# Gates of an expert layer multiplied in by ScalarE in place of GpSimd, one copy per token pair

## The chip, the cores and the metric

One core of a Trainium2 chip: TensorE (matmul), VectorE, ScalarE, GpSimd and SyncE, each with its own instruction stream, joined by semaphores. The metric is the device time of one execution in microseconds (us), lower is better.

## The reference, cut to what matters

The program is a decoder layer on x, 32 sequences of 256 tokens with 256 channels, all float32: a linear attention, an alignment with a context, and a feed-forward layer with 16384 small experts. The change is in the last part. Each token scores 64 + 64 keys per head, takes the best 8 of the sums in each of 8 heads, and so has 64 experts with a score sc each:

```python
wd = down[indices]
hmid = jnp.einsum('bnd,bnhkd->bnhk', inputs, wd)
hmid = jax.nn.sigmoid(sc) * jax.nn.gelu(hmid, approximate=False)
wu = up[indices]
return jnp.einsum('bnhk,bnhkd->bnd', hmid, wu)
```

The sigmoid of the score is the gate. Only 4096 of the experts can be chosen (64 x 64 pairs of keys).

## The kernel before, in words

Stage one (to about 230 us) is the attention and the distances of the alignment, stage two (to about 560 us) the alignment path and its result, stage three the experts; the change is in stage three, lines 848 to 1275.

Stage three gathers nothing. It takes 256 tokens at a time (a group, 32 in all) and computes the Gelu of all 4096 experts for all of them, then multiplies it by a dense matrix of coefficients, which is zero but for the chosen ones, and multiplies that by `up`. A group's work is cut into 16 quarters (the code's `NQ`; the name is the document's):

- `hidden(g, q)`, TensorE, lines 995 to 1007: the product of x and `down` for 2 x 128 experts. `gelu(g, q)`, ScalarE, lines 1103 to 1107, takes it out of PSUM.
- `hots(g, q)`, VectorE, lines 1201 to 1213: for eight token pairs (`TQ = 8`; a pair is token t of both halves of the group, with its 2 x 64 picks on the partitions) two one-hot matrices, `hot_hi` (128x1024) from the high part of the index and `hot_lo` (128x512) from the low part, by comparing with an iota.
- `gated(g, q)`, GpSimd, lines 950 to 956: `hot_lo` times the gate, in place, one instruction for the eight pairs.
- `coefs(g, q)`, TensorE, lines 1009 to 1019: hot_hi times gated hot_lo, 16 small matmuls, which gives the coefficients in PSUM.
- `coefs(g, q)`, VectorE, lines 1215 to 1223: that times the Gelu, in place in `gelh`.
- `output(g)`, TensorE, lines 1021 to 1030: 64 matmuls with `up` after the last quarter, then VectorE's layer norm (`norm` and `scale`), with the square root on ScalarE (`std`, line 1109).
- `route(g, a)`, VectorE: the top 8 and the indices of a later group, from TensorE's `score`; `gates(g, a)` is ScalarE's sigmoid, `turn_vals` and `vals_cols` transpose indices and gates.

The order of each engine is written out by hand, and each runs its own loop over the groups:

- TensorE, in quarter q of group g: `coefs(g, q)`, then `hidden(g+1, q)`; the transposes `turn_vals` after coefs 10 and `turn` after coefs 15; then the tail: `score`, `output`, `score`, `output`.
- VectorE: `hots(g, q+3)`, then `coefs(g, q)`; `norm` of the group before at q = 0, `scale` at q = 6; in TensorE's tail the two `route`.
- ScalarE: `gelu(g+1, q)` in each quarter; `vals_cols` ahead of it at q = 11, `norm_in` (the batch norm, an Identity with scale and bias per partition, line 1080) at q = 15; `std` behind it at q = 3; in the tail `raw_in` and two `gates`.
- GpSimd: `gated(g, q)`, nothing else. SyncE: the loads and stores, 256 KB each, a few per group.

`hot_hi` and `hot_lo` have four buffers, the PSUM banks of `hidden` and of `coefs` two each: `hidden(q)` waits for gelu(q-2), and TensorE's `coefs(q)` for VectorE's coefs(q-2):

```python
pe.wait_ge(gated_ready, g * NQ + (q + 1))
if later(g, 1) or q >= 2:
    pe.wait_ge(coef_ready, g * NQ + (q - 1))
```

ScalarE changes its function table (ACT_TABLE_LOAD) between Gelu, Sqrt and Sigmoid.

Of the kernel before, what the change touches and what calls it, by code (L numbers as in the profile page):

```python
# [15 lines left out]
ALU = mybir.AluOpType  # L16
ACT = mybir.ActivationFunctionType
AX = mybir.AxisListType

P = 128  # L20
# [5 lines left out]
def decoder_layer(nc, x, xT, ctx_rows_d, ctx_cols_d, wqkvT_d, bqkv_d, projT_d, projb_d, gamma_d, beta_d, wq_d,  # L26
# [19 lines left out]
    with ctx:  # L46
# [3 lines left out]
        def sem(name):  # L50
            return ctx.enter_context(nc.semaphore(name))
# [94 lines left out]
        pool_rests, dve_rests, act_rests = sem("pool_rests"), sem("dve_rests"), sem("act_rests")  # L146
# [16 lines left out]
        valsT_mm = sem("valsT_mm")  # L163
        valsT_ready = sem("valsT_ready")
        hot_ready = sem("hot_ready")
        gated_ready = sem("gated_ready")
        a_mm = sem("a_mm")
        coef_ready = sem("coef_ready")
        h_mm = sem("h_mm")
# [12 lines left out]
        def rest(eng, spare):  # L182

            eng.sem_inc(spare, 1)  # L184

        def later(b, n):

            return not (isinstance(b, int) and b < n)

        def pipeline(eng, stages, peel, unroll=2, total=NB):  # L190

            def step(i, par):
                for stage, lag in stages:
                    if lag is None:
                        stage()
                        continue
                    b = i - lag
                    if not isinstance(b, int) or 0 <= b < total:  # L200
                        stage(b, (par + lag) % 2)
            for i in range(peel):
                step(i, i % 2)
            with eng.Fori(0, (total - peel) // unroll) as j:
                for u in range(unroll):
                    step(j * unroll + (peel + u), (peel + u) % 2)
            for i in range(total, total + max(lag or 0 for _, lag in stages)):
                step(i, i % 2)
# [8 lines left out]
        with ExitStack() as st:  # L217
# [33 lines left out]
            block = st.enter_context(nc.Block())  # L251
# [295 lines left out]
        with ExitStack() as st:  # L547
# [32 lines left out]
            block = st.enter_context(nc.Block())  # L580
# [267 lines left out]
        with ExitStack() as st:  # L848
            def se(name, shape, dt=F32):
                return st.enter_context(nc.sbuf_tensor(name, shape, dt))  # L850
# [3 lines left out]
            NQ = 16  # L854
            TQ = P // NQ
            CL = 32
            BUFS = 4
# [4 lines left out]
            hot_lo = se("hot_lo", [P, BUFS, TQ, 2 * CL])  # L862
# [14 lines left out]
            valsT = se("valsT", [P, 2, 3, P])  # L877
# [18 lines left out]
            def groups(eng, step):  # L896

                for g in range(2):
                    step(g, g)
                with eng.Fori(1, GROUPS // 2 - 1) as j:  # L900
                    for par in range(2):
                        step(2 * j + par, par)
                for g in range(GROUPS - 2, GROUPS):
                    step(g, g % 2)

            def within(g, n):

                return not isinstance(g, int) or g + n < GROUPS

            block = st.enter_context(nc.Block())  # L910
# [34 lines left out]
                for par in range(2):  # L945
                    sp.wait_ge(y_out[par], 16 * GROUPS // 2)

            @block.gpsimd
            def _(pool):
                def gated(g, par, q):  # L950

                    pool.wait_ge(hot_ready, g * NQ + (q + 1))
                    rest(pool, pool_rests)
                    pool.tensor_tensor(hot_lo[:, q % BUFS], hot_lo[:, q % BUFS],  # L954
                                       valsT[:, par, 2, TQ * q:TQ * (q + 1), None].to_broadcast([P, TQ, 2 * CL]),
                                       ALU.mult).then_inc(gated_ready, 1)

                def step(g, par):
                    for q in range(NQ):
                        gated(g, par, q)  # L960
                groups(pool, step)

            @block.tensor
            def _(pe):
                def turn(g, par):
# [42 lines left out]

                def coefs(g, q):

                    pe.wait_ge(gated_ready, g * NQ + (q + 1))
                    if later(g, 1) or q >= 2:
                        pe.wait_ge(coef_ready, g * NQ + (q - 1))
                    for t in range(TQ):
                        for half in range(2):
                            rows = slice(half * P // 2, (half + 1) * P // 2)
                            mm = pe.matmul(ps_a[q % 2][rows, t * 2 * CL:(t + 1) * 2 * CL], hot_hi[:, q % BUFS, t, rows],  # L1017
                                           hot_lo[:, q % BUFS, t, :], start=True, stop=True)
                    mm.then_inc(a_mm, 1)
# [51 lines left out]
            @block.scalar  # L1071
            def _(act):
                def norm_in(g):

                    act.wait_ge(xT_mm, g + 1)
                    if later(g, 1):
                        act.wait_ge(score_mm, 2 * g)
                    rest(act, act_rests)
                    for k in range(CC):
                        last = act.activation(xnT[:, k, :, :], ps_xT[:, k, :, :], ACT.Identity,  # L1080
                                              scale=bn_scale[:, k:k + 1], bias=bn_shift[:, k:k + 1])
                    last.then_inc(xn_ready, 1)

                def raw_in(g):
                    if later(g, 1):
                        act.wait_ge(h_mm, NQ * g)
                    rest(act, act_rests)
                    act.activation(x2T[:, :, :, :], ps_xT[:, :, :, :], ACT.Copy).then_inc(x2T_ready, 1)

                def gates(g, a):  # L1090
                    act.wait_ge(sel_ready, 2 * g + (a + 1))
                    if later(g, 1):
                        act.wait_ge(valsT_mm, g)
                    rest(act, act_rests)
                    act.activation(vals[:, 2, a, :], sel[:, :, :].rearrange("p h k -> p (h k)"), ACT.Sigmoid)\  # L1095
                        .then_inc(gate_ready, 1)

                def vals_cols(g, par):
                    act.wait_ge(valsT_mm, g + 1)
                    rest(act, act_rests)  # L1100
                    act.activation(valsT[:, par], ps_vals[:, :, :], ACT.Copy).then_inc(valsT_ready, 1)

                def gelu(g, par, q):
                    act.wait_ge(h_mm, g * NQ + (q + 1))
                    rest(act, act_rests)
                    act.activation(gelh[:, par, 2 * q:2 * q + 2, :, :].rearrange("p c a t -> p c (a t)"), ps_h[q % 2],  # L1106
                                   ACT.Gelu).then_inc(gel_ready, 1)

                def std(g):
                    act.wait_ge(var3_ready, g + 1)  # L1110
                    rest(act, act_rests)
                    act.activation(sd3[:, :], mv3[:, :, 1], ACT.Sqrt, bias=eps_col[:, :]).then_inc(std3_ready, 1)  # L1112

                act.wait_ge(norm_ready, 1)
                norm_in(0)
                raw_in(0)
                for q in range(NQ):
                    act.wait_ge(dnT_mm, q + 1)
                    act.activation(dnT[:, :, 2 * q:2 * q + 2, :], ps_dn[q % 4], ACT.Copy).then_inc(dnT_ready, 1)
                gates(0, 0)  # L1120
                for q in range(NQ):
                    gelu(0, 0, q)
                gates(0, 1)
                vals_cols(0, 0)
                norm_in(1)
                raw_in(1)
                gates(1, 0)
                gates(1, 1)

                def step(g, par):  # L1130
                    for q in range(NQ):
                        if q == 11 and within(g, 1):
                            vals_cols(g + 1, 1 - par)
                        if q == NQ - 1 and within(g, 2):
                            norm_in(g + 2)
                        if within(g, 1):
                            gelu(g + 1, 1 - par, q)
                        if q == 3 and later(g, 1):
                            std(g - 1)
                    if within(g, 2):  # L1140
                        raw_in(g + 2)
                        gates(g + 2, 0)
                        gates(g + 2, 1)
                groups(act, step)
                std(GROUPS - 1)

            @block.vector
# [171 lines left out]
```

## Time and profile before

| | |
|---|---|
| median of 3 runs | 3227.6 us (3226.84 to 3234.14) |
| the profiled execution, its own time | 3220.41 us |
| its span, first to last instruction | 3218.7 us |
| TensorE busy, matmuls | 2910.1 us, 90% |
| VectorE busy | 2772.7 us, 86% |
| ScalarE busy | 735.8 us, 23%, 1302 instructions |
| GpSimd busy | 596.7 us, 19%, 599 instructions |
| mean granted TensorE clock | 0.930 |

The profile is one execution. Its span leaves out what lies before the first and after the last instruction (1.7 us here). In its rows PE is TensorE's matmuls, PEld its weight loads, DVE VectorE, ACT ScalarE, POOL GpSimd; L1017 is line 1017 of the kernel. A row of a group says how long its engine was busy with it, the mean of one, and how long the engine stood idle just before it, with what ended the idle time. A row in order of time gives the start, the duration, and in brackets the idle time before. Instructions of one engine can overlap by some ns, so the distance from start to start is what one costs in a row of them. Sums over the span mix three stages; the last one has about 2600 of the 3219 us.

### The profile page before, as it was taken

The numbers are of one execution on the slowest core, as the hardware profiler recorded it, in microseconds if no ns is written. First come the engines' busy times: TensorE is split into PE (matmuls) and PEld (weight loads), VectorE is DVE, ScalarE is ACT, GpSimd is POOL, SyncE is SP. The second block draws the span as 40 slices with busy tenths as digits, with TensorE's granted clock in tenths as the row PEclk, the third lists the DMA queues.
The fourth block names the chain that finished last, engine by engine and source line by source line (L and its number), as shares of the span: only waits on it lengthen the run. The fifth ranks groups of instructions, "written<-read, shape, count | busy, mean of one in ns | idle before, by whom it ended". The sixth has DMA issues, their size and how long they took to land. (4 is left out here: it accounts for less than half of the span.)

```text
span 3218.7 us, 81351 instructions
## 1 busy us (share of the span) xinstructions
PE 2910.1 (90%) x30756; PEld 2216.2 (69%) x30756; DVE 2772.7 (86%) x8246; ACT 735.8 (23%) x1302; POOL 596.7 (19%) x599
## 2 busy tenths in 40 slices
PE   8981037889999999999999999999999999999997
PEld 5651025567777777777777777777777777777776
DVE  5557978699999999999999999999999999999965
ACT  4540024312222222222222222222222222222210
POOL 1230000022222222222222222222222222222221
PEclk8985555889999999999999999999999999999997
DMA  5441014300000000000000000000000000000000
GB/s 165 140 128 52 0 59 150 119 2 12 12 12 12 12 12 12 12 12 12 12 12 12 12 12 12 12 12 12 12 12 12 12 12 12 12 12 12 8 8 8
DMA packets 88584, 93.94 MB, mean 29 GB/s; under 512 B 6109, under 2 KB 86910, under 8 KB 88062
## 3 DMA queue, kind: packets, MB, share of 16 engines
q1 hardware_dynamic: 88206, 88.74, 9.0%
q8 instruction: 257, 4.21, 0.5%
q14 instruction: 121, 0.99, 0.1%
HBM read 60.94 MB, written 27.79 MB: 28 GB/s over the span
## 5 line engine op out<-in xcount | busy, mean ns | idle before, releaser
L954 POOL TENSOR_TENSOR hot_lo<-hot_lo,valsT 128x512 f32<-128x512 f32 x512 | 535.3, 1046 | 2409.1 <-DVE hot_lo L1211 2409.1
L1004 PE MATMUL bank<-x2T,dnT 128*64 128x256 f32 x8192 | 978.7, 381 | 0.4 <-ACT gelh L1106 0.4
L1209 DVE TENSOR_TENSOR hot_hi<-iota,valsT 128x1024 f32<-128x1024 f32 x512 | 858.1, 1676 | 52.4 <-issue 36.2
L1027 PE MATMUL bank<-up,gelh 128*128 128x256 f32 x4096 | 894.4, 379 | 3.7 <-DVE gelh L1222 3.7
L1027 PEld LDWEIGHTS bank<-up,gelh 128*128 128x128 f32 x4096 | 778.4, 190 | 135.4 <-issue 28.7
L1004 PEld LDWEIGHTS bank<-x2T,dnT 128*64 128x64 f32 x8192 | 578.4, 137 | 209.1 <-issue 12.9
L1017 PEld LDWEIGHTS bank<-hot_lo,hot_hi 128*64 128x64 f32 x16384 | 561.6, 140 | 170.1 <-issue 132.1
L1017 PE MATMUL bank<-hot_lo,hot_hi 128*64 128x64 f32 x16384 | 587.2, 226 | 41.3 <-DVE gelh L1222 36.0
L1106 ACT ACTIVATE gelh<-bank 128x512 f32<-128x512 f32 x512 | 305.7, 597 | 857.3 <-PE bank L1004 856.6
L1222 DVE TENSOR_TENSOR gelh<-bank,gelh 128x512 f32<-128x512 f32 x512 | 347.1, 678 | 51.9 <-issue 29.7
L1211 DVE TENSOR_TENSOR hot_lo<-offs,valsT 128x512 f32<-128x512 f32 x512 | 349.4, 682 | 0.0
L982 PE MATMUL bank<-keymap,xnT 128*128 128x512 f32 x512 | 240.6, 614 | 9.4 <-DVE top_i L1159 6.2
L1159 DVE FIND_INDEX8 top_i<-top,bank 128x8 uint32<-128x64 f32 x1024 | 205.0, 223 | 0.0
L1155 DVE MAX8 top<-bank 128x8 f32<-128x64 f32 x1024 | 140.5, 213 | 62.3 <-PE bank L982 62.1
L982 PEld LDWEIGHTS bank<-keymap,xnT 128*128 128x128 f32 x512 | 97.1, 195 | 120.6 <-issue 114.7
L1106 ACT ACT_TABLE_LOAD x62 | 79.5, 1283 | 367.1 <-PE bank L1004 367.1
L677 PE MATMUL bank<-fold,lo_hi 128*80 128x32 f32 x4 | 0.7, 327 | 178.0 <-DVEq L780 178.0
L677 PEld LDWEIGHTS bank<-fold,lo_hi 128*80 128x80 f32 x4 | 0.6, 243 | 178.2 <-DVEq L780 178.2
L1095 ACT ACTIVATE vals<-sel 128x64 f32<-128x64 f32 x64 | 16.4, 256 | 414.1 <-DVE sel L1169 413.7
L1095 ACT ACT_TABLE_LOAD x32 | 41.1, 1283 | 304.0 <-DVE sel L1169 304.0
L1173 DVE FIND_INDEX8 sel_i<-sel,pair 128x8 uint32<-128x64 f32 x512 | 101.0, 220 | 0.0
L1186 DVE TENSOR_TENSOR pick<-pick,top_i 128x512 f32<-128x512 f32 x128 | 82.8, 688 | 4.8
(140 smaller groups left out, 1987.0 us busy)
## 6 DMA issues: line engine op xcount, KB each, us to landing
x_scratch<-x_sb SPq DMA_DIRECT2D x64, 256.0 KB, 2.2
xT_sb<-in_xT SPq DMA_DIRECT2D x32, 256.0 KB, 2.9
x_sb<-in_x SPq DMA_DIRECT2D x32, 256.0 KB, 2.9
x_again<-x_scratch SPq DMA_DIRECT2D x32, 256.0 KB, 2.7
x_tile<-x_scratch SPq DMA_DIRECT2D x32, 256.0 KB, 3.0
x_res<-x_scratch SPq DMA_DIRECT2D x32, 256.0 KB, 2.9
out_y<-yo SPq DMA_DIRECT2D x32, 256.0 KB, 2.2
gelh<-in_table SPq DMA_DIRECT2D x4, 1024.0 KB, 8.8
```

What stands on the lines that cost most here:

```text
L954: pool.tensor_tensor(hot_lo[:, q % BUFS], hot_lo[:, q % BUFS], valsT[:, par, 2, TQ * q:TQ * (q + 1), None].to_broadcast([P, TQ, 2 * CL]), ...
L982: mm = pe.matmul(ps_score[p][:, :], xnT[:, k, a, :], keymap[:, k, p * NH * NK:(p + 1) * NH * NK], start=(k == 0), stop=(k == CC - 1))
L1004: mm = pe.matmul(ps_h[q % 2][rows, c, :], dnT[:, k, 2 * q + c, rows], x2T[:, k, :, :].rearrange("p a t -> p (a t)"), start=(k == 0), stop= ...
L1017: mm = pe.matmul(ps_a[q % 2][rows, t * 2 * CL:(t + 1) * 2 * CL], hot_hi[:, q % BUFS, t, rows], hot_lo[:, q % BUFS, t, :], start=True, stop ...
L1027: mm = pe.matmul(ps_out[:, a, :], gelh[:, par, c, a, :], up[:, c, :], start=(c == 0), stop=(c == CL - 1))
L1106: act.activation(gelh[:, par, 2 * q:2 * q + 2, :, :].rearrange("p c a t -> p c (a t)"), ps_h[q % 2], ACT.Gelu).then_inc(gel_ready, 1)
L1155: dve.max(out=top[:, p, h, :], in_=ps_score[p][:, h * NK:(h + 1) * NK])
L1159: last = dve.max_index(out=top_i[:, p, h, :], in_max=top[:, p, h, :], in_values=ps_score[p][:, h * NK:(h + 1) * NK])
L1173: dve.max_index(out=sel_i[:, h, :], in_max=sel[:, h, :], in_values=pair[:, h, :, :].rearrange("p a b -> p (a b)"))
L1209: dve.tensor_tensor(hot_hi[:, q % BUFS], iota[:, None, 0:P].to_broadcast([P, TQ, P]), valsT[:, par, 0, some, None].to_broadcast([P, TQ, P] ...
L1211: dve.tensor_tensor(hot_lo[:, q % BUFS], offs[:, None, :].to_broadcast([P, TQ, 2 * CL]), valsT[:, par, 1, some, None].to_broadcast([P, TQ, ...
L1222: dve.tensor_tensor(some, ps_a[q % 2][:, :].rearrange("p (t a c) -> p c a t", t=TQ, a=2), some, ALU.mult)\
```

## The change

GpSimd's block of stage three is removed. ScalarE multiplies the gates in: eight activations per quarter, one per token pair t, each 128x64, with the gates of that pair as the scale per partition. Its quarter q does `gated(g, q + 2)` behind `gelu(g + 1, q)` and ahead of `std`; the first two quarters of group 0 are done ahead of the loop, behind `gates(1, 1)`. TensorE waits for ScalarE's semaphore in place of GpSimd's.

```diff
-            @block.gpsimd
-            def _(pool):
-                def gated(g, par, q):
-
-                    pool.wait_ge(hot_ready, g * NQ + (q + 1))
-                    rest(pool, pool_rests)
-                    pool.tensor_tensor(hot_lo[:, q % BUFS], hot_lo[:, q % BUFS],
-                                       valsT[:, par, 2, TQ * q:TQ * (q + 1), None].to_broadcast([P, TQ, 2 * CL]),
-                                       ALU.mult).then_inc(gated_ready, 1)
-
-                def step(g, par):
-                    for q in range(NQ):
-                        gated(g, par, q)
-                groups(pool, step)
-
...
                 def coefs(g, q):
 
-                    pe.wait_ge(gated_ready, g * NQ + (q + 1))
+                    pe.wait_ge(gated_act, g * NQ + (q + 1))
...
+                def gated(g, par, q):
+
+                    act.wait_ge(hot_ready, g * NQ + (q + 1))
+                    rest(act, act_rests)
+                    for t in range(TQ):
+                        at = TQ * q + t
+                        last = act.activation(hot_lo[:, q % BUFS, t, :], hot_lo[:, q % BUFS, t, :], ACT.Identity,
+                                              scale=valsT[:, par, 2, at:at + 1])
+                    last.then_inc(gated_act, 1)
+
...
                 gates(1, 0)
                 gates(1, 1)
+                gated(0, 0, 0)
+                gated(0, 0, 1)
...
                         if within(g, 1):
                             gelu(g + 1, 1 - par, q)
+                        if q + 2 < NQ:
+                            gated(g, par, q + 2)
+                        elif within(g, 1):
+                            gated(g + 1, 1 - par, q + 2 - NQ)
                         if q == 3 and later(g, 1):
                             std(g - 1)
```

`rest` adds one to a semaphore that nothing waits for. `later(b, n)` is true from group n on, `within(g, n)` up to n groups before the end.

## Rows read from the trace of the kernel before

**Rows 1.** Busy time by stretches: us; each engine busy (instructions); clock; DMA share; GB/s
```profile
1537.19:1582.46 45.27, 45.06 (x776) 34.35 (x776) 43.73 (x53) 14.50 (x22) 15.64 (x15) 1.00 0.06 20
1582.46:1617.15 34.69, 34.69 (x146) 27.29 (x145) 29.13 (x171) 2.88 (x5) 1.04 (x1) 1.00 0.01 1
732.69:3066.29 2333.60, 2320.92 (x26652) 1793.49 (x26651) 2163.38 (x6496) 504.26 (x783) 483.69 (x465) 1.00 0.04 12
```

**Rows 2.** Order of time, TensorE: start, us, line, operation, tiles, count [idle before]
```profile
1556.79 1.90 PE L1004 MATMUL bank<-x2T,dnT 128*64 128x256 f32 x16
1558.52 1.10 PE L1017 MATMUL bank<-hot_lo,hot_hi 128*64 128x64 f32 x32
1559.45 1.90 PE L1004 MATMUL bank<-x2T,dnT 128*64 128x256 f32 x16
1561.49 1.15 PE L1017 MATMUL bank<-hot_lo,hot_hi 128*64 128x64 f32 x32
...
1646.51 0.55 PE L992 MATMUL bank<-ident,vals 128*128 128x128 f32 x3
...
1661.03 0.66 PE L973 MATMUL bank<-ident,x_tile 128*128 128x128 f32 x4
```

**Rows 3.** Order of time, VectorE, around the end of quarter 6
```profile
1558.93 1.21 DVE L1209 TENSOR_TENSOR hot_hi<-iota,valsT 128x1024 f32<-128x1024 f32 x1
1560.06 0.68 DVE L1211 TENSOR_TENSOR hot_lo<-offs,valsT 128x512 f32<-128x512 f32 x1
1560.66 0.68 DVE L1222 TENSOR_TENSOR gelh<-bank,gelh 128x512 f32<-128x512 f32 x1
1561.27 1.78 DVE L1209 TENSOR_TENSOR hot_hi<-iota,valsT 128x1024 f32<-128x1024 f32 x1
1562.97 0.68 DVE L1211 TENSOR_TENSOR hot_lo<-offs,valsT 128x512 f32<-128x512 f32 x1
```

**Rows 4.** Order of time, GpSimd, same stretch
```profile
1560.92 1.04 POOL L954 TENSOR_TENSOR hot_lo<-hot_lo,valsT 128x512 f32<-128x512 f32 x1 [2.39 <-DVE hot_lo L1211]
```

**Rows 5.** Order of time, ScalarE, quarters 3 to 7 of the same group
```profile
1548.18 0.60 ACT L1106 ACTIVATE gelh<-bank 128x512 f32<-128x512 f32 x1 [2.06 <-PE bank L1004]
1548.80 1.28 ACT L1112 ACT_TABLE_LOAD   x1
1550.09 0.29 ACT L1112 ACTIVATE sd<-mv,eps_col 128x2 f32<-128x2 f32 x1
...
1558.82 0.60 ACT L1106 ACTIVATE gelh<-bank 128x512 f32<-128x512 f32 x1 [2.06 <-PE bank L1004]
```

**Rows 6.** Order of time, TensorE, one quarter of the last group
```profile
3159.32 1.98 PE L1017 MATMUL bank<-hot_lo,hot_hi 128*64 128x64 f32 x32 [0.93 <-DVE gelh L1222]
```

**Rows 7.** Order of time, ScalarE, stage two
```profile
457.47 0.49 ACT L644 ACTIVATE ramp<-iota,bounds 77x256 f32<-77x256 f32 x1
457.87 0.28 ACT L649 ACTIVATE sd<-mv,eps_col 128x2 f32<-128x2 f32 x1
```

**Rows 8.** Groups by line, ScalarE: busy us, mean ns of one; idle before
```profile
L1106 ACT ACT_TABLE_LOAD x62 | 79.5, 1283 | 367.1 <-PE bank L1004 367.1
...
L1088 ACT ACTIVATE x2T<-bank 128x512 f32<-128x512 f32 x32 | 18.9, 592 | 0.0
...
L1101 ACT ACTIVATE valsT<-bank 128x384 f32<-128x384 f32 x32 | 15.5, 485 | 1.1 <-PE bank L992 1.1
```

**Rows 9.** Order of time, ScalarE, stage one
```profile
11.47 0.46 ACT L414 ACTIVATE qT<-bank,bias 16x256 f32<-16x256 f32 x1
11.94 0.47 ACT L415 ACTIVATE kT<-bank,bias 16x256 f32<-16x256 f32 x1
```

**Rows 10.** Order of time, TensorE, third quarter of group 0
```profile
656.71 1.98 PE L1017 MATMUL bank<-hot_lo,hot_hi 128*64 128x64 f32 x32 [14.78 <-DVE gelh L1222]
```

**Rows 11.** Busy time by stretches, around the last group
```profile
3110.90:3113.60 2.70, 0.00 (x0) 0.00 (x0) 2.70 (x4) 0.60 (x1) 0.84 (x2) 1.00 0.00 0
...
3147.70:3148.50 0.80, 0.79 (x15) 0.80 (x17) 0.80 (x1) 0.00 (x0) 0.49 (x1) 0.50 0.00 0
```

More of the change, by code:

```diff
@@ L165, in decoder_layer @@
         hot_ready = sem("hot_ready")
-        gated_ready = sem("gated_ready")
+        gated_act = sem("gated_act")
         a_mm = sem("a_mm")
```

## The prediction

> **What bounds the kernel now.** I read the busy time by stretches first [rows 1]. From the first coefs of group 1 to that of group 30, TensorE is busy 2320.92 of 2333.60 us; that is 29 group periods of 80.47 us. One group has a quarter loop (45.27 us, all engines at work) and a tail of 34.69 us, in which TensorE never rests and ScalarE and GpSimd are nearly idle. So the time is 32 times a TensorE group, and a change pays or costs only by what TensorE waits inside the quarter loop.
>
> Next, TensorE's order of time in that loop [rows 2]. A quarter is coefs (0.93 us from start to start) and hidden (1.73 us): 2.66 us if nothing is late, as from the hidden at 1556.79 to that at 1559.45. Sixteen of them with the two groups of transposes, 0.55 and 0.66 us, are 43.77 us, and with the tail 78.46. So TensorE loses 80.47 - 78.46 = 2.0 us per group now. Where, the row at 1561.49 says: coefs starts 2.04 us after hidden instead of 1.73, and it starts 0.15 us after a VectorE product ends (1560.66 + 0.68 = 1561.34) [rows 2, 3].
>
> VectorE's rows give the reason [rows 3, 4]. The same hot_hi compare takes 1.13 us to the next start at 1558.93, with GpSimd idle since 1558.53, and 1.70 us at 1561.27, while GpSimd multiplies the gates in (1560.92 to 1561.96). The two get in each other's way. A VectorE quarter is 1.70 + 0.60 + 0.61 = 2.91 us with GpSimd, 2.34 without: over TensorE's 2.66 in the one case, under it in the other.
>
> ScalarE's order of time is the last view [rows 5]. A Gelu starts 0.13 us after hidden ends (1556.79 + 1.90 = 1558.69, Gelu at 1558.82), takes 0.60 us, and ScalarE then sleeps 2.06 us. Two table loads stand around the square root at quarter 3; today they hide in that sleep.
>
> **What goes.** 512 GpSimd multiplies of about 1.04 us [rows 4] and with them VectorE's 0.57 us per quarter. VectorE is then no bound in the loop; that is worth at most the 2.0 us per group. In the last group, which has no hidden work, TensorE waits for VectorE in every quarter (0.93 us idle each [rows 6]). About eleven quarters at 0.57 less give 6 us.
>
> **What comes.** 8 Identity activations per quarter, 4096 in all, each 128x64, SBUF to SBUF, with one operand read per partition (the scale). The trace has none of this shape. Nearest is the ramp of stage two: 128-wide work on SBUF with one such operand (its bias), 256 elements, next start 0.40 us later [rows 7]. Two copies give the element price: (592 - 485) / 128 = 0.84 ns [rows 8]. 192 elements fewer leave 0.40 - 0.16 = 0.24 us start to start. The ramp's busy time is 0.09 longer than its slot, so the last of a row ends 0.09 later. Bounds: at 11.47 and 11.94 two one-operand activations did not overlap at all (0.47 us for 0.46 busy) [rows 9], which makes 0.24 + 0.09 = 0.33; below, a price of 0.21 if the shortest form saves a little more. I take 0.24, since ramp and copies agree in memory and partitions and those two rows start on different partitions. Eight cost 1.92 us; with the Gelu's slot (0.60 - 0.09 = about 0.50) ScalarE has 2.42 us of work in a 2.66 us quarter. It fits as a sum. It doesn't fit as a chain.
>
> **The chain.** gated(q+2) stands on ScalarE behind gelu(q), which waits for hidden(q). From the end of hidden(q): 0.13 to the Gelu, 0.50 its slot, 1.92 the copies, 0.09 the last one's end, 0.15 handover to TensorE (that of the VectorE product above, the nearest row): 2.79 us. TensorE meanwhile has the rest of the way: coefs(q+1) starts 0.17 us before hidden(q) is recorded as ended, then 0.93 + 1.73; it wants coefs(q+2) 2.49 us after that end. It waits 0.30 us, in every second quarter, since one wait shifts both. The clock of the loop is then ScalarE's handover, not VectorE.
>
> **The table loads lose their cover.** The Gelu of quarter 0 comes after the gates' sigmoid: its load (1.28 us, as the one at 1548.80 [rows 5]) now stands ahead of gated(2): wait 0.30 + 1.28 = 1.58 us at coefs(2). At quarter 3 ScalarE does gelu(3), gated(5), load, square root, load, gelu(4), gated(6): 0.13 + 0.50 + 1.92 + 1.28 + 0.29 + 1.28 + 0.50 + 1.92 + 0.09 + 0.15 = 8.06 us after hidden(3). TensorE wants coefs(6) at 2.49 + 0.30 + 2.66 = 5.45: wait 2.6 us. The five other pairs wait 0.30 each, and valsT's copy ahead of gelu(11) adds about 0.4: 1.9 us. A coefs that follows a wait is also 0.05 us longer (1.15 at 1561.49, 1.10 at 1558.52 [rows 2]): 0.3 over these waits. Together 1.6 + 2.6 + 1.9 + 0.3 = 6.4 us per group.
>
> The Identity itself brings no load: the Gelus have 62 loads in 31 groups [rows 8], two per group, one after the sigmoids and one after the square root, and so none after the batch norm's Identity, which already runs between the Gelus of quarters 14 and 15. By the row a load costs 1.28 us and the next activation follows at once (1548.80 to 1550.09). The Trainium skill, "ScalarE: Activation LUTs", section "What ACT_TABLE_LOAD costs", states about 2.66 us for every switch, the load and a drain of 1.38 us; that would add some 4 us per group, an estimate of about 120 us in all. The trace doesn't show this drain: the load starts 0.02 us after the Gelu's end, and I go by the row.
>
> **What costs nothing.** The wait moves from GpSimd's queue to ScalarE's: queued behind it are the Gelus, valsT's copy, the square root and the batch norm, and each is in the sums above or (batch norm, x2T, gates) lies around the tail, where ScalarE is free over 30 us. SP's and GpSimd's DMA queues get nothing new. At the start gated(0,0) and (0,1), 2 x 1.92 us, now stand behind gates(1,1); TensorE stood still for 14.78 us until 656.71 there anyway, and then ran at half pace (1.98 us for a coefs of 1.10) [rows 10]. That pause covers them, but the two quarters that ran ahead of it now come behind it, at the half pace that later ones had. Without the cover it would be those two quarters, 5 us once: between 0 and 5, I take 0.
>
> **The sum.** Per group 6.4 - 2.0 = +4.4 us; 29 periods: +128. The first group has no square root and the next to last no tail of scores: +2 each. The last: -6. Together +126. The profiled execution took 3220.4 us (span 3218.7), so 3346; the median of the runs is 7 us over it: 3353 us.
>
> **The rivals.**
> *Copies without overlap* (0.33 us each): ScalarE has 0.50 + 2.64 = 3.14 us per quarter and is itself the bound: 16 x 3.14 = 50.2, with loads, square root, valsT and batch norm (1.28 + 2.85 + 0.4 + 0.9) 55.7 us against 45.3, and more for each handover: +11 us per group, about 3550. For it: [rows 9]. Against: the overlap of ramp and square root in [rows 7]. 0.10.
> *The clock falls.* TensorE shows half pace after 14.78 us of waiting [rows 10], and in the last group a granted clock of 0.50 (1.2 GHz) after a few us with little work; in 2.7 us without a matmul at the end of the group before it stays at 1.00 (2.4 GHz) [rows 11]. The new wait at coefs(6) is 2.6 us, close to both. A quarter at half clock costs 2.66 us more; about one per group: +77, about 3430. 0.14.
> *Other side: ScalarE hides it.* The mechanism is the end of the VectorE and GpSimd conflict: if copies are so short that gated(q+2) is there in time even behind the loads, TensorE gains the 2.0 us x 29 and the 6 us: 3164. It decides at 0.14 us per copy: the waits at coefs(2) and (6) are 8 and 16 copies less 0.34 and 0.93 us of slack, and sum to today's loss there; above it the change is slower. The one-operand slot that rows show is nearly three times that with 256 elements, and 0.24 scaled. 0.03.
> *Loads that hold longer than 1.28 us* behind eight copies in flight: twice the row for three loads per group, 3.84 x 29 = 111, about 3464. No row shows it. 0.03.
> *It does less than it says*: hot_hi stays at 1.70 us for another reason. VectorE's 2.91 us per quarter would then still be covered mostly by the slower loop; within 20 us of the forecast. 0.02, inside the range.
>
> **How the numbers follow.** Forecast 0.66, no overlap 0.10, clock 0.14, other side 0.03, loads 0.03, the rest 0.04. Each 0.01 us of a copy is worth about 0.7 us per group, 20 us in all; 0.21 gives 3290, 0.27 gives 3413. From 3280 to 3450 holds these and the clock. What a measurement can tell from no change is 0.3%, 10 us; with the 0.03 of the other side and 0.02 for something between, faster 0.03, same 0.02, slower 0.95.
>
> **What would show it.** Right: group periods near 85 us; 4096 activations about 0.33 us busy, 0.24 apart; hot_hi 1.21 everywhere; TensorE waits in coefs put down to ScalarE, about 1.6 us at quarter 2 and 2.6 at quarter 6; GpSimd gone from the stage. Wrong: coefs without waits, copies 0.15 apart or 0.33 apart, or a loop still paced by VectorE.

## The result, and the profile after

The changed kernel takes 3360.7 us, the median of four runs (3359.97 to 3364.82), the kernel before 3229.2 us in the same runs. The ratio is 1.0413 [1.0401, 1.0425]: slower by 4.1%, 131 us. The profiled execution took 3360.92 us, 140.5 more than that of before; the account below is made between these two. Ratios here and below go by the undisturbed executions; runs 7 and 8 each had one at a much lower granted clock (3533.1 and 4446.4 us), which counts in their medians alone.

The busy times of the page, and the first line of the chain that ended last (shares of the span by engine):

```profile
PE 2948.6 (88%) x30756; PEld 2183.9 (65%) x30756; DVE 2560.2 (76%) x8246; ACT 1697.2 (51%) x5398; POOL 61.6 (2%) x87
...
PE 65%; ACT 10%; issue 5%; DVE 2%; DVEq 0%; ACTq 0%
```

VectorE has 213 us less to do, GpSimd 535 us less, ScalarE 961 us more. ScalarE is busy for half of the span only, yet a tenth of the chain, some 330 us, runs through it. Busy time by stretches, cut at the first coefs of group 1, of group 30 and of the last group (columns as in [rows 1]), says where the time went (a period is the time from the first coefs of a group to that of the next):

```profile
737.47:3211.72 2474.25, 2357.05 (x26652) 1767.76 (x26652) 1973.00 (x6497) 1373.81 (x4495) 0.00 (x0) 0.99 0.04 11
3211.72:3288.50 76.78, 72.84 (x900) 56.86 (x899) 40.97 (x56) 48.01 (x165) 0.00 (x0) 1.00 0.03 9
3288.50:3359.10 70.60, 50.75 (x641) 45.17 (x640) 35.81 (x56) 25.85 (x99) 0.00 (x0) 0.89 0.03 9
```

The first line stands against the last of [rows 1]: 2474.25 - 2333.60 = 140.65 us, and that is 29 periods of 85.32 in place of 80.47 us, 4.85 more each. Group 30 is 1.6 us longer (75.17 before), the last group 6.6 us shorter (77.24 before). Group 1 begins 4.8 us later, but so do the first transposes of stage three (620.67 against 615.85), so this comes from the stages ahead and not from the change.

Where the 4.85 us of a group are, TensorE's order of time shows, here from the second to the seventh quarter of one group:

```profile
1508.54 1.90 PE L989 MATMUL bank<-x2T,dnT 128*64 128x256 f32 x16
1511.74 1.15 PE L1002 MATMUL bank<-hot_lo,hot_hi 128*64 128x64 f32 x32 [1.30 <-ACT hot_lo L1100]
1512.73 1.90 PE L989 MATMUL bank<-x2T,dnT 128*64 128x256 f32 x16
1514.46 1.10 PE L1002 MATMUL bank<-hot_lo,hot_hi 128*64 128x64 f32 x32
1515.39 1.90 PE L989 MATMUL bank<-x2T,dnT 128*64 128x256 f32 x16
1517.31 1.15 PE L1002 MATMUL bank<-hot_lo,hot_hi 128*64 128x64 f32 x32
1518.29 1.90 PE L989 MATMUL bank<-x2T,dnT 128*64 128x256 f32 x16
1520.02 1.10 PE L1002 MATMUL bank<-hot_lo,hot_hi 128*64 128x64 f32 x32
1520.95 1.90 PE L989 MATMUL bank<-x2T,dnT 128*64 128x256 f32 x16
1525.39 1.15 PE L1002 MATMUL bank<-hot_lo,hot_hi 128*64 128x64 f32 x32 [2.54 <-ACT hot_lo L1100]
```

Without a wait coefs starts 1.73 us after hidden, as at 1514.46 (1512.73 + 1.73). At quarter 2 it starts 3.20 us after, a loss of 1.47; at quarter 6 it starts 4.44 after, a loss of 2.71. At quarter 4 the loss is 0.19 (1517.31 - 1515.39 = 1.92), and the row has no bracket for it: without a wait two records overlap by 0.17 us (1.90 us long, 1.73 to the next), so a wait of 0.19 leaves 0.02 of idle time. So the sum of the waits misses the small ones, and only distances from start to start show them.

ScalarE's order of time beside it:

```profile
1507.90 1.28 ACT L1091 ACT_TABLE_LOAD   x1 [11.62 <-PE bank L989]
1509.19 0.60 ACT L1091 ACTIVATE gelh<-bank 128x512 f32<-128x512 f32 x1
1509.69 2.01 ACT L1100 ACTIVATE hot_lo<-hot_lo,valsT 128x64 f32<-128x64 f32 x8
1511.59 0.58 ACT L1091 ACTIVATE gelh<-bank 128x512 f32<-128x512 f32 x1
...
1517.91 2.01 ACT L1100 ACTIVATE hot_lo<-hot_lo,valsT 128x64 f32<-128x64 f32 x8
1519.94 1.28 ACT L1107 ACT_TABLE_LOAD   x1
1521.23 0.29 ACT L1107 ACTIVATE sd<-mv,eps_col 128x2 f32<-128x2 f32 x1
1521.55 1.28 ACT L1091 ACT_TABLE_LOAD   x1
1522.84 0.60 ACT L1091 ACTIVATE gelh<-bank 128x512 f32<-128x512 f32 x1
1523.33 2.00 ACT L1100 ACTIVATE hot_lo<-hot_lo,valsT 128x64 f32<-128x64 f32 x8
```

ScalarE sleeps 11.62 us until the first hidden of the group wakes it, then loads the Gelu's table, does the Gelu and the copies: they end at 1509.69 + 2.01 = 1511.70, and coefs starts at 1511.74. At quarter 3 two loads and the square root stand between one Gelu and the next, and the copies for quarter 6 end at 1525.33. Eight copies are 1.90 us to the next start (1509.69 to 1511.59), 0.24 each. The costliest groups and the sums of the waits (engine, line, what it waited for, us in total, times, longest) close the picture:

```profile
L1100 ACT ACTIVATE hot_lo<-hot_lo,valsT 128x64 f32<-128x64 f32 x4096 | 1027.6, 337 | 29.9 <-DVE hot_lo L1212 29.9
...
L1210 DVE TENSOR_TENSOR hot_hi<-iota,valsT 128x1024 f32<-128x1024 f32 x512 | 623.3, 1217 | 52.4 <-issue 36.8
...
L1091 ACT ACT_TABLE_LOAD x62 | 79.5, 1283 | 356.8 <-PE bank L989 356.3
...
PE bank L1002 <- ACT hot_lo L1100: 129.4, 64, 12.0
```

hot_hi takes 1.217 us in the mean; before it was 1.676, since four fifths of the 512 had the longer of the two prices in [rows 3]. The Gelu has 62 loads as before [rows 8]: the new Identity brings none. And of the waits long enough to be told as idle time there are 64, two per group but for the start and the end of the stage.

One thing more shows only when groups are compared. From the fourth period on their lengths alternate, 84.54 and about 86.15 us. This is the wait at quarter 6 of the next group in TensorE's order of time, and under it the granted clock of eight us around that place in four groups running, and of one us behind the wait (columns as in [rows 1]):

```profile
1605.49 1.90 PE L989 MATMUL bank<-x2T,dnT 128*64 128x256 f32 x16
1609.93 1.92 PE L1002 MATMUL bank<-hot_lo,hot_hi 128*64 128x64 f32 x32 [2.53 <-ACT hot_lo L1100]
1611.63 2.80 PE L989 MATMUL bank<-x2T,dnT 128*64 128x256 f32 x16
1614.26 1.10 PE L1002 MATMUL bank<-hot_lo,hot_hi 128*64 128x64 f32 x32
```

```profile
1523.35:1531.35 8.00, 5.94 (x108) 4.47 (x110) 4.93 (x9) 7.16 (x28) 0.00 (x0) 1.00 0.12 40
1608.67:1616.67 8.00, 6.74 (x94) 5.25 (x96) 4.38 (x8) 5.70 (x23) 0.00 (x0) 0.79 0.25 74
1693.99:1701.99 8.00, 5.88 (x106) 4.41 (x108) 4.93 (x9) 7.17 (x28) 0.00 (x0) 1.00 0.23 65
1779.31:1787.31 8.00, 6.68 (x94) 5.22 (x96) 4.32 (x8) 5.71 (x23) 0.00 (x0) 0.79 0.21 69
...
1610.90:1611.90 1.00, 1.00 (x20) 0.97 (x19) 0.00 (x0) 1.00 (x5) 0.00 (x0) 0.50 0.06 16
```

The wait is the same (2.53 and 2.54 us), but in the second group coefs takes 1.92 us instead of 1.15 and hidden 2.80 instead of 1.90: behind the wait TensorE runs at the lower of its two levels (0.50, 1.2 GHz) for coefs and most of hidden. It costs (1611.63 - 1609.93 - 0.98) + (1614.26 - 1611.63 - 1.73) = 1.62 us here. The same window shows 0.79 in 14 of the 29 groups (every second one, but for one place near the start) and 1.00 in the other 15; by the distance from coefs(6) to coefs(7) the 14 lose between 1.37 and 1.63 us each, 22 us of the 140 in all.

### The profile page after: what moved, and what is told of

Same layout as the page of the kernel before. It is cut to its first block, busy times and chain, and to the rows that moved or that the text cites. A ratio compares the mean times of both kernels' runs of the same rounds, so it can differ in the third digit from the quotient of the medians.

```text
span 3359.1 us, 84654 instructions
## 1 busy us (share of the span) xinstructions
PE 2948.6 (88%) x30756; PEld 2183.9 (65%) x30756; DVE 2560.2 (76%) x8246; ACT 1697.2 (51%) x5398; POOL 61.6 (2%) x87
## 4 chain that ended last, share of the span: by engine, by line
PE 65%; ACT 10%; issue 5%; DVE 2%; DVEq 0%; ACTq 0%
PE bank L1012 26%; PE bank L989 20%; PE bank L1002 12%; PE bank L967 7%; ACT hot_lo L1100 7%; ACT L1091 1%; ACT xnT L1065 1%; PE bank L977 0%; DVE top_i L1160 0%; DVE hot_hi L1210 0%; DVE hot_lo L1212 0%; ACT sd L1107 0%; ACT L1107 0%; ACT gelh L1091 0%; DVE gelh L1223 0%
## 5 line engine op out<-in xcount | busy, mean ns | idle before, releaser
L1100 ACT ACTIVATE hot_lo<-hot_lo,valsT 128x64 f32<-128x64 f32 x4096 | 1027.6, 337 | 29.9 <-DVE hot_lo L1212 29.9
L1002 PEld LDWEIGHTS bank<-hot_lo,hot_hi 128*64 128x64 f32 x16384 | 546.1, 141 | 307.6 <-ACT hot_lo L1100 257.3
L1002 PE MATMUL bank<-hot_lo,hot_hi 128*64 128x64 f32 x16384 | 596.9, 227 | 144.6 <-ACT hot_lo L1100 129.4
L989 PEld LDWEIGHTS bank<-x2T,dnT 128*64 128x64 f32 x8192 | 556.3, 139 | 239.2 <-issue 22.2
L1210 DVE TENSOR_TENSOR hot_hi<-iota,valsT 128x1024 f32<-128x1024 f32 x512 | 623.3, 1217 | 52.4 <-issue 36.8
```

What stands on the lines that cost most here:

```text
L989: mm = pe.matmul(ps_h[q % 2][rows, c, :], dnT[:, k, 2 * q + c, rows], x2T[:, k, :, :].rearrange("p a t -> p (a t)"), start=(k == 0), stop= ...
L1100: last = act.activation(hot_lo[:, q % BUFS, t, :], hot_lo[:, q % BUFS, t, :], ACT.Identity, scale=valsT[:, par, 2, at:at + 1])
L1210: dve.tensor_tensor(hot_hi[:, q % BUFS], iota[:, None, 0:P].to_broadcast([P, TQ, P]), valsT[:, par, 0, some, None].to_broadcast([P, TQ, P] ...
```

## The experiments

Three theories stood at the start. **A, the handover chain:** ScalarE has time enough, but its copies stand behind a Gelu that waits for hidden, and the table loads stand between; the loss is at coefs(2) and coefs(6) and goes when the chain gets shorter or the copies get out of it. **B, ScalarE's total work** sets the pace: then only less of it helps. **C, the copies disturb** the other engines by their traffic to memory: then the loss stays wherever they stand. Line numbers are those of the profile of the kernel in question; unless said otherwise the edit is made to the changed kernel, and the ratio is to the kernel before. Periods are the mean over the 29 groups from group 1 to group 30.

**1. The square root's table loads away.**

```diff
-                    act.activation(sd3[:, :], mv3[:, :, 1], ACT.Sqrt, bias=eps_col[:, :]).then_inc(std3_ready, 1)
+                    act.activation(sd3[:, :], mv3[:, :, 1], ACT.Identity, bias=eps_col[:, :]).then_inc(std3_ready, 1)
```

> The changed kernel with the last layer norm's square root replaced by an Identity: it leaves out that square root, and with it the two table loads at quarter 3. Theory A (the time is lost where TensorE waits for ScalarE's handover, most of it behind table loads): the wait of 2.7 us at coefs(6) shrinks to the 0.2 of the other pairs, the half-clock quarter behind it is gone in every second group, the group period falls from 85.3 to about 82.1 us, and the time to about 1.013 of the kernel before. Theory B (ScalarE's total work in the loop is the bound, wherever it stands): only the 2.9 us of loads and square root go, the half-clock quarters stay or shift: about 1.02. Theory C (copies disturb TensorE or VectorE through the memory, not by waits): no change, 1.04.

Measured: 3262.8 us, ratio 1.0105 [1.0088, 1.0122], period 82.08. Of the two waits of a group one is left, that of quarter 2:

```profile
1317.55 1.15 PE L1002 MATMUL bank<-hot_lo,hot_hi 128*64 128x64 f32 x32 [1.30 <-ACT hot_lo L1100]
```

The granted clock is 1.00 in each of the groups, so the half clock is gone with the long wait. Two loads of 1.28 us in an 85-us group make 29 x 3.24 = 94 us of the 140 with the clock's share, by where they stand: A asked for 1.013, B for 1.02.

**2. The loads of the sigmoid away too.**

```diff
-                    act.activation(vals[:, 2, a, :], sel[:, :, :].rearrange("p h k -> p (h k)"), ACT.Sigmoid)\
+                    act.activation(vals[:, 2, a, :], sel[:, :, :].rearrange("p h k -> p (h k)"), ACT.Identity)\
```

> As the run before, and the gates' sigmoid replaced by an Identity too, so that no table load is left in the stage: it leaves out the sigmoid and that square root. Theory A: the wait of 1.3 to 1.5 us at coefs(2) goes as well, period about 80.7 us, which is the period of the kernel before (80.5): time 1.000, within 0.004. What is left is 0.2 us at every second quarter. Theory B: ScalarE has 40 us of work in a loop of 44: nothing more would be lost than in the run before less 1.3 us, about the same number, so this run tells A from C (1.04) only.

Measured: 3220.4 us, ratio 0.998 [0.9969, 0.9991], period 80.80. TensorE has no idle time in the loop that the trace tells; the rest over a free period (run 9) is the chain itself, without loads. C is out as the cause of the 140 us: the copies are all there, at the same place.

**3. One quarter more of lead.** The copies for quarter q + 3 instead of q + 2, at the same place in the queue.

```diff
+                gated(0, 0, 2)
...
-                        if q + 2 < NQ:
-                            gated(g, par, q + 2)
+                        if q + 3 < NQ:
+                            gated(g, par, q + 3)
                         elif within(g, 1):
-                            gated(g + 1, 1 - par, q + 2 - NQ)
+                            gated(g + 1, 1 - par, q + 3 - NQ)
```

> The changed kernel with the copies one quarter further ahead: gated(q+3) behind gelu(q), not gated(q+2); all work and all loads stay. Theory A: the chain from hidden(q) to coefs has 2.66 us more; the waits at coefs(2) and in the pairs vanish, the one at quarter 6 or 7 shrinks to under 1 us (ScalarE's 43.9 us of work nearly fill TensorE's 44.1 us loop), period 79.7 to 80.4: time 0.993 to 1.000 of the kernel before. Theory B and C: nothing about the amount of work or of traffic changes, so 1.035 to 1.04.

Measured: 3196.1 us, ratio 0.9899 [0.9882, 0.9915], period 79.92, a little better than expected. No copy and no load is taken away, so B is out. coefs no longer waits for the copies. What is left is late by the same loads, one step on: hidden waits for the Gelu at quarter 6.

```profile
1551.00 1.10 PE L1002 MATMUL bank<-hot_lo,hot_hi 128*64 128x64 f32 x32
1552.52 1.95 PE L989 MATMUL bank<-x2T,dnT 128*64 128x256 f32 x16 [0.42 <-ACT gelh L1091]
```

**4. Half of the copies,** with the lead and the loads of the changed kernel.

```diff
-                    for t in range(TQ):
+                    for t in range(TQ // 2):
```

> The changed kernel with four of the eight copies of each quarter left out (half of the gates are not multiplied in). Theory A: 0.95 us less per quarter. The pairs' wait (0.2) goes, coefs(2) waits 0.5 us instead of 1.47, coefs(6), with two sets of copies in its chain, 0.9 instead of 2.7; no half-clock quarter; period about 80.2, time 0.995 to 1.000. Theory B, with ScalarE's work as the bound: 15 us of work less per group, no wait at all, period 78.8, 0.98. Theory C, by memory traffic: half of the loss stays, 1.02.

Measured: 3213.9 us, ratio 0.9956 [0.9939, 0.9973], period 80.46. B asked for 0.98. The two waits are there, each shorter by what the missing copies take:

```profile
1303.57 1.15 PE L1002 MATMUL bank<-hot_lo,hot_hi 128*64 128x64 f32 x32 [0.35 <-ACT hot_lo L1100]
...
1315.31 1.15 PE L1002 MATMUL bank<-hot_lo,hot_hi 128*64 128x64 f32 x32 [0.88 <-ACT hot_lo L1100]
```

1.30 - 0.35 = 0.95 us, four copies of 0.24. And 2.54 - 0.88 = 1.66: the chain to coefs(6) has two rounds of copies in it, eight fewer are 1.92 us, and TensorE comes 0.25 us sooner, as the 0.19 us at coefs(4) and its 0.05 us of length are gone. A holds in size.

**5. The longer lead and no loads:** the edits of 1, 2 and 3 together.

> Copies a quarter further ahead (as in the run with gated(q+3)), and no table loads (square root and sigmoid replaced by Identity, which leaves both out). ScalarE then has 41 us of work in a loop of 44 and nothing late. If the 2.0 us per group that TensorE lost in the kernel before are VectorE's conflict with GpSimd and nothing else, TensorE is without waits but for the batch norm's: period 78.8 to 79.2, time 0.983 to 0.987 of the kernel before. If something of the copies themselves slows TensorE or VectorE, it stays over 79.5, 0.99 or more.

Measured: 3166.1 us, ratio 0.9804 [0.9788, 0.982], period 79.05. So 4096 copies on ScalarE, with nothing late behind them, leave a loop within 0.3 us of one in which no engine multiplies the gates in (run 9, 78.79).

**6. The same, with GpSimd's multiply beside it.** GpSimd does a product of the old shape on a tile of its own, with the old wait for VectorE; nobody waits for it.

```diff
+                def beside(g, q):
+                    pool.wait_ge(hot_ready, g * NQ + (q + 1))
+                    rest(pool, pool_rests)
+                    pool.tensor_tensor(idle[:, :, :], idle[:, :, :],
+                                       ones_p[:, :, None].to_broadcast([P, TQ, 2 * CL]), ALU.mult)
+                    pool.drain()
...
```

> The run with gated(q+3) and no loads, and GpSimd doing per quarter a multiply of the old shape on a tile of its own that nobody waits for, started by the same semaphore as in the kernel before (square root and sigmoid left out as there). It adds only GpSimd's traffic. If the conflict is what cost the kernel before its 2.0 us per group: hot_hi back from 1.22 to about 1.7 us, VectorE's quarter 2.9 us, TensorE waiting for VectorE again, period 80.0 to 80.6, time 0.997 to 1.002. If the gain of the run beside it came from somewhere else: hot_hi and period as there, 0.985.

Measured: 3272.4 us, ratio 1.0132 [1.0115, 1.0149], period 82.18. The direction was as expected, the size missed: the period is 3.1 us over that of run 5, where 80.0 to 80.6 us, 1.0 to 1.6 over it, was expected. hot_hi is back at its old price, but more hangs on it here:

```profile
L1119 ACT ACTIVATE hot_lo<-hot_lo,valsT 128x64 f32<-128x64 f32 x4096 | 1033.0, 335 | 196.1 <-DVE hot_lo L1232 191.8
...
L1230 DVE TENSOR_TENSOR hot_hi<-iota,valsT 128x1024 f32<-128x1024 f32 x512 | 857.7, 1675 | 51.2 <-issue 37.0
```

With a lead of three the copies come right behind VectorE's one-hots, and a slower VectorE holds up ScalarE (191.8 us, against 41.7 in run 5) and all that is queued behind the copies. So this run mixes two things; runs 9 and 10 ask the same question of the kernel before.

**7. The longer lead, and the loads taken to the tail.** The square root goes behind the loop, and a Gelu of one element behind the gates loads the Gelu's table while ScalarE has nothing to do. VectorE's `scale`, which needs the square root, goes to its tail.

```diff
+                def warm():
+                    act.activation(spare[:, :], eps_col[:, :], ACT.Gelu)
+
...
-                        if q == 3 and later(g, 1):
-                            std(g - 1)
...
+                    if later(g, 1):
+                        std(g - 1)
+                    if within(g, 2):
...
+                        warm()
...
-                        if q == 6 and later(g, 1):
-                            scale(g - 1, 1 - par)
...
+                    if later(g, 1):
+                        scale(g - 1, 1 - par)
+                        dve.drain()
```

> A whole version: gated(q+3); the square root (and VectorE's scale) moved into TensorE's tail, and an activation of one element after the last sigmoid of a group, which brings the Gelu table there, so that no load stands in the quarter loop. By the chain: no wait in the loop but a few tenths at the batch norm, period 78.8 to 79.3, time 0.982 to 0.987: faster than both kernels. By a bound of ScalarE's total work: as the run with gated(q+3) alone, 0.990.

Measured: 3181.9 us, ratio 0.9853 [0.9834, 0.9873], period 79.42. It is faster than both kernels: 1.5% under the one before, and by 0.9853 / 1.0413 some 5.4% under the changed one. Groups 4, 6 and so on to 28 are 0.4 to 1.6 us longer than the 79.03 us that most of the others have, as in run 5. In these groups TensorE waits at quarter 3 for a VectorE product (0.61 us in group 6, the first two rows), and VectorE starts its first hot_hi of the group late; in group 7 it starts it at once (third row):

```profile
1138.24 1.15 PE L1003 MATMUL bank<-hot_lo,hot_hi 128*64 128x64 f32 x32 [0.61 <-DVE gelh L1230]
1131.55 1.22 DVE L1217 TENSOR_TENSOR hot_hi<-iota,valsT 128x1024 f32<-128x1024 f32 x1 [2.84 <-PE bank L1003]
1208.84 1.22 DVE L1217 TENSOR_TENSOR hot_hi<-iota,valsT 128x1024 f32<-128x1024 f32 x1
```

The bracket names a coefs that had ended 0.96 us before; in the other traces it names nothing (the row under run 10). This stop of 2.7 us or more stands at the same 13 places in every trace of this case, the kernel before included, and at no other start of a group from group 1 on. They are the places where the code's loop, whose body holds two groups, starts over. In run 5 the first hot_hi of group 6 comes 0.87 us after the group's first coefs, and no time is lost; here, with `scale` in VectorE's tail, it comes 2.11 us after it. What VectorE does in the stop, no trace shows.

**8. The lead of the changed kernel, the copies ahead of the Gelu.** In each quarter the same copies, for q + 2, stand before `gelu(q)` and not behind it.

```diff
+                        if q + 2 < NQ:
+                            gated(g, par, q + 2)
+                        elif within(g, 1):
+                            gated(g + 1, 1 - par, q + 2 - NQ)
...
                         if within(g, 1):
                             gelu(g + 1, 1 - par, q)
-                        if q + 2 < NQ:
-                            gated(g, par, q + 2)
-                        elif within(g, 1):
-                            gated(g + 1, 1 - par, q + 2 - NQ)
```

> The changed kernel with the two orders swapped on ScalarE: gated(q+2) ahead of gelu(q) in each quarter, in place of behind it. Same work, same loads, same lead. By the chain the copies no longer wait for hidden(q): they start when gelu(q-1) is issued, so this is the lead of one quarter more in another way: no wait at coefs(2), under 1 us in quarters 4 to 7, period 79.7 to 80.3, time 0.988 to 0.998. If the lead itself (the distance of copy and use) were what matters, it would stay at 1.04.

Measured: 3200.4 us, ratio 0.9898 [0.9878, 0.9918], period 79.94: the same as run 3, and with the same wait left at quarter 6:

```profile
1315.74 1.95 PE L989 MATMUL bank<-x2T,dnT 128*64 128x256 f32 x16 [0.42 <-ACT gelh L1091]
```

It is nearly the same order as in run 3, too: with the copies for q + 2 ahead of gelu(q), those for q + 3 stand right behind gelu(q). Only one set of copies has changed places with the square root, and one with ScalarE's activations in the tail. So run 8 confirms run 3; it can't tell the distance of copy and use from the place in the queue, as its expectation wanted to.

**9. The kernel before, without the gates' product.** Here the edit is made to the kernel before: GpSimd's block is left out, and TensorE waits for VectorE's one-hots.

```diff
...
-                    pe.wait_ge(gated_ready, g * NQ + (q + 1))
+                    pe.wait_ge(hot_ready, g * NQ + (q + 1))
```

> The kernel before without GpSimd's gate multiply (the gates are left out altogether); TensorE waits for VectorE's one-hots directly. ScalarE as before. If the 2.0 us per group that TensorE loses in the kernel before come from GpSimd beside VectorE: hot_hi 1.22 us throughout, VectorE's quarter 2.34, TensorE without waits in the loop, period 78.8 to 79.0, the last group 6 us shorter, time 0.980 to 0.984 of the kernel before. If they come from elsewhere, over 0.99.

**10. The same, with GpSimd's multiply beside it,** on a tile of its own as in run 6.

> The same, with GpSimd doing per quarter a multiply of the old shape on a tile of its own, started by the same semaphore; nobody waits for it (the gates are left out as in the run beside it). Nothing but GpSimd's traffic is added. If the conflict is the cause: hot_hi back to 1.7, period 80.3 to 80.6, time 0.997 to 1.002. If GpSimd's place in the chain (TensorE waiting for its product) was what cost the time: as the run without it, 0.982.

Measured: run 9 3162.5 us, ratio 0.9803 [0.9787, 0.9819], period 78.79, last group 70.11 us; run 10 3224.9 us, ratio 0.9996 [0.9986, 1.0005], period 80.46, last group 77.19. The compare in run 9, then in run 10 (costliest groups):

```profile
L1194 DVE TENSOR_TENSOR hot_hi<-iota,valsT 128x1024 f32<-128x1024 f32 x512 | 623.9, 1218 | 52.5 <-issue 36.9
```

```profile
L1213 DVE TENSOR_TENSOR hot_hi<-iota,valsT 128x1024 f32<-128x1024 f32 x512 | 857.7, 1675 | 53.3 <-issue 36.6
```

In run 10 nobody waits for GpSimd's product, and the time of before is there (0.9996), in the loop and in the last group. What the kernel before loses to GpSimd is therefore not the step in the chain to TensorE but the 0.46 us by which its product lengthens a hot_hi in the mean. And run 9 gives the price of a free group: 78.76 us in most of them.

The groups of the kernel before alternate as well, by about 1 us (79.96 and 81.04 us, groups 7 and 8), at a granted clock of 1.00 throughout. The longer ones are those with VectorE's stop of run 7:

```profile
1295.59 1.22 DVE L1209 TENSOR_TENSOR hot_hi<-iota,valsT 128x1024 f32<-128x1024 f32 x1 [2.74 <-issue]
```

Run 9 has the same stops and no period over 79.1 us, run 10 has them and alternates: with GpSimd's product beside it VectorE, at 2.91 us per quarter against TensorE's 2.66, has no time left to make the stop good.

**11. The longer lead and only the Gelu's table warmed:** run 3 with the `warm()` of run 7; the square root stays at quarter 3.

> A whole version: gated(q+3), and a Gelu of one element after the last sigmoid of each group, so that the load ahead of gelu(0) stands in the tail; the square root stays at quarter 3 with its two loads. The run with gated(q+3) alone lost 0.4 us at quarter 6 and about as much in all again around it; with 1.28 us less of ScalarE's work in the loop that goes: period 79.0 to 79.2, time 0.981 to 0.985, not slower than the version with the square root in the tail (0.985).

Measured: 3183.6 us, ratio 0.9871 [0.9855, 0.9888], period 79.47. This missed its expectation: the load in the tail gives 0.44 us per group over run 3, less than thought, as the square root's two loads at quarter 3 still use up most of the lead: from coefs(6) to coefs(7) are 2.99 us (3.43 in run 3, 2.66 without a wait). The interval overlaps that of run 7, so which of the two versions is better isn't settled.

## Why the prediction was right, and where it was off

The forecast was 3353 us and slower, measured are 3360.7. It held by the mechanism it named, and by most of its terms.

- **Slower by ScalarE's handover and not by its work: shown.** Run 3 and run 8, two forms of the same step, keep every copy and load and are 1.0% under the kernel before (0.9899 and 0.9898); run 4 takes half of the copies away and finds both waits shortened by what its copies take in their chains.
- **The copy.** Taken at 0.24 us from start to start, measured 0.24; busy 337 ns. So *copies without overlap* is out. The ramp, from which the 0.24 was scaled, is 77x256 by its row and not 128 wide, as the prediction has it; the price held all the same. The Trainium skill, "ScalarE: Activation LUTs", section "What ACT_TABLE_LOAD costs", has 186 ns, 93 for an operand that is read per partition and 0.833 per element, of which back-to-back instructions overlap 93: by that, an estimate of 239 ns for this shape, and the trace agrees (1.90 us for eight).
- **The loads.** They lost their cover as told: 1.58 us forecast at coefs(2), 1.47 measured; 2.6 at coefs(6), 2.71 measured. The copies ahead of a load end at 1519.92 and it starts at 1519.94; the square root starts 0.01 us after its end. So *loads that hold longer* is out too. The same section of the Trainium skill states 2.66 us per switch; the trace doesn't agree, as it shows the load's 1.28 us alone.
- **The five other pairs** were put at 0.30 us each; four are 0.19, and in place of the fifth the three quarters at the end of the loop have 0.06 to 0.08. The term that was mis-sized is the handover to TensorE: 0.15 us from VectorE's row, while from ScalarE it is about 0.05 (1511.70 to 1511.74, 1525.33 to 1525.39). These pairs and valsT's copy were to be 1.9 us; they are about 1.1, with the 0.15 us that the scores start later behind the batch norm.
- **The free group** was summed to 78.46 us; run 9 has 78.76. So before lost 1.7 us per group and not 2.0. Run 10 shows that the reason given, VectorE and GpSimd in each other's way, is all of it; VectorE's stop in every second group, which makes the loss uneven, the prediction didn't see.
- Without the clock, the sum per group comes out near: forecast 6.4 - 2.0 = 4.4, in the groups at full clock 84.54 - 80.47 = 4.1.
- **The clock** was only a rival (0.14), and part of it came. A quarter at half clock in every group was priced at 2.66 us each, 77 us in all; about every second group has it, and it costs 1.6 us there, 22 us in all. Run 1 makes the wait go, and the fall of the clock with it. 0.76 us per group (22 / 29) are the clock's, and 4.09 of the 4.85 us are left for the other terms. The forecast's sum had nothing for it, and it was in part luck that the total came so near: the other terms of the periods were too high by nearly half as much.
- **The ends.** The last group gained 6.6 us, forecast 6. Group 30 lost 1.6 of the 2. The first group was to lose 2 and lost nothing that can be told apart from the later start of the stage.
- **The sum.** Between the profiled executions it was to be 126 us and was 140.5: the clock 22 more, the other terms of the periods 29 x 0.31 = 9 less, the stages ahead 4.8 more, the ends 3 less. The forecast then put 7 us on top, by which the median of before stood over its profiled execution; after, the two agree to 0.2 us. So 14.5 us that were missed show as 7.7; that half is luck.
- **Other side.** hot_hi did come down to 1.22 us, and run 5 comes, with the loads away, to 3166.1 us, where this rival was priced at 3164: the gain was there to be had. Without leaving anything out, run 7 has 3181.9 us.

## What to carry to other kernels

An engine that is busy for half of the time can set the pace: look at what stands in its queue behind an instruction that waits for the engine it feeds, and sum that chain, loads of tables too, against the time until the result is wanted. If the chain is too long, do the new work one step further ahead of its use before touching its cost; here that was worth 5% (run 3 against the changed kernel). And when an engine is relieved, ask first whether it was slow for its own work or for a neighbour's: a product on GpSimd that nobody waited for took back the whole 2% that leaving the gates out had given (runs 9 and 10).

## What the runs showed that was not expected

- After a wait of 2.5 us without a matmul TensorE's clock fell to the lower of its two levels (granted clock 0.50 just behind the wait, 0.79 over eight us) in 14 of 29 groups, nearly always every second one, and not in the others, with equal waits (2.53 and 2.54 us) behind the same work. From group 5 on they are the second group of each pass of the loop; VectorE's stop stands in the first. Whether the two have to do with each other is open; no run tried it.
- VectorE stood still for 2.7 to 3.6 us at the start of groups 4, 6 and so on to 28, in all 13 traces. It cost time where VectorE had no slack, with GpSimd's product beside it or `scale` in its tail: about 1 us per such group in the kernel before, 0.4 to 1.6 in run 7.
- The handover from ScalarE to TensorE took about 0.05 us, that from VectorE 0.15 us [rows 2, 3].
- A GpSimd product of 128x512 elements (1.04 us) stretched the mean of VectorE's two-input compare from 1218 to 1675 ns, though the two worked on different tiles (runs 9 and 10).
